# Softmax sums read out through 32x32 block transposes in a fused adaLN transformer block

## The edit

The two 16-row halves are no longer swapped over whole 128x512 tiles. Each `pv_ps[h]` is transposed in 32x32 blocks into `zt`. There the sums of a block lie in one column, so 16 columns of each h hold all of them. The reciprocal is taken of these 128x32 numbers, and a third block transpose, which reads each of them 16 times, spreads them to the layout of the output. ScalarE's copy into `z_sb` is gone; bank 0 of `pv_ps` is now released by the first transpose on VectorE, bank 1 by the `scalar_tensor_tensor` after the second. The scratch area for dynamic DMA is set to 2048.

```diff
-        z_sb = sb("z_sb", [P, G * P])
+        zt = sb("zt", [P, NH, G * P])
+        rz = sb("rz", [P, NH, G * P // 32])
+        zb = sb("zb", [P, G * P])
...
                     nc.scalar.activation(o_sb[:, n % 2], pv_ps[0][:], ACT.Copy, scale=halves_sb[:, 0:1]).then_inc(kept, 1)
-                    if n:
-                        act.wait_ge(o_ready, 2 * n)
-                    nc.scalar.activation(z_sb[:], pv_ps[0][:], ACT.Copy, scale=halves_sb[:, 1:2]).then_inc(kept, 1)
...
                     dve.wait_ge(pv_done, NU * b + LAST_PV[qt][1] + 1)
-                    dve.wait_ge(kept, 2 * n + 2)
+                    dve.wait_ge(kept, n + 1)
+                    done = 5 * n
+
+                    for h in range(NH):
+                        nc.vector.transpose(zt[:, h], pv_ps[h][:]).then_inc(norm_step, 1)
+                    nc.vector.scalar_tensor_tensor(o_sb[:, n % 2], pv_ps[1][:], halves_sb[:, 1:2], o_sb[:, n % 2],
+                                                   ALU.mult, ALU.add).then_inc(norm_step, 1)
+
+                    sums = zt[:].rearrange("p h n -> p (h n)")[:, 16:16 + 2 * 496].rearrange("p (h n) -> p h n", h=NH)[:, :, 0:496:32]
+                    dve.wait_ge(norm_step, done + 2)
+                    nc.vector.reciprocal(rz[:], sums).then_inc(norm_step, 1)
+                    dve.wait_ge(norm_step, done + 4)
+                    nc.vector.transpose(zb[:], rz[:].rearrange("p h c -> p c h").unsqueeze(3).to_broadcast([P, G * P // 32, NH, 16])).then_inc(norm_step, 1)
+                    dve.wait_ge(norm_step, done + 5)
                     for c in range(2):
-
-                        w, k = slice(c * 2 * P, (c + 1) * 2 * P), 8 * n + 4 * c
-
-                        nc.vector.scalar_tensor_tensor(z_sb[:, w], pv_ps[1][:, w], halves_sb[:, 0:1], z_sb[:, w],
-                                                       ALU.mult, ALU.add).then_inc(norm_step, 1)
-                        nc.vector.scalar_tensor_tensor(o_sb[:, n % 2, w], pv_ps[1][:, w], halves_sb[:, 1:2], o_sb[:, n % 2, w],
-                                                       ALU.mult, ALU.add).then_inc(norm_step, 1)
-                        dve.wait_ge(norm_step, k + 1)
-                        nc.vector.reciprocal(z_sb[:, w], z_sb[:, w]).then_inc(norm_step, 1)
-                        dve.wait_ge(norm_step, k + 3)
-                        nc.vector.stream_shuffle(z_sb[:, w], z_sb[:, w], SWAP).then_inc(norm_step, 1)
-                        dve.wait_ge(norm_step, k + 4)
-                        nc.vector.tensor_tensor(o_sb[:, n % 2, w], o_sb[:, n % 2, w], z_sb[:, w], ALU.mult).then_inc(o_ready, 1)
+                        w = slice(c * 2 * P, (c + 1) * 2 * P)
+                        nc.vector.tensor_tensor(o_sb[:, n % 2, w], o_sb[:, n % 2, w], zb[:, w], ALU.mult).then_inc(o_ready, 1)
...
                     if first and before:
 
-                        if h == 0:
-                            pe.wait_ge(kept, 2 * before)
-                        else:
-                            pe.wait_ge(norm_step, 8 * before - 2)
+                        pe.wait_ge(norm_step, 5 * (before - 1) + (1 if h == 0 else 3))
...
-    nc = bacc.Bacc("TRN2", target_bir_lowering=False, num_devices=1)
+    nc = bacc.Bacc("TRN2", target_bir_lowering=False, num_devices=1, dynamic_dma_scratch_size=2048)
```

More of the change, by code:

```diff
@@ L58 @@
 LAST_PV = [[max(u for u in range(NU) if UNITS[u][:2] == (qt, h)) for h in range(NH)] for qt in range(NT)]
-SWAP = [(p + 16) % 32 for p in range(32)]
 FIRST = """
```

## The computation

```python
mod = (silu(c) @ wmod).reshape(4, 6, 1, -1)          # sa, ca, ga, sb, cb, gb; |ga|, |gb| at least 0.25
h = layernorm(x) * (1 + ca) + sa
q, k, v = h @ Wq, h @ Wk, h @ Wv                      # rope on q and k
scores = where(causal, q @ k.T / sqrt(16), -inf)      # 32 query heads, 4 to a kv head
x = x + ga * (softmax(scores) @ v) @ Wo
h = layernorm(x) * (1 + cb) + sb
x1, x2 = split(h @ w12.T + b12)
x = x + gb * ((silu(x1) * x2) @ w3.T + b3)
```

## Where the time went without the edit

| what | before |
|---|---|
| median of 3 runs | 322.83 us (321.88 to 325.0) |
| profiled execution: time, span in the trace | 323.69 us, 322.0 us |
| TensorE matmul busy | 259.7 us (81%) |
| VectorE busy | 232.6 us (72%) |
| ScalarE busy | 127.5 us (40%) |
| GpSimd busy | 121.9 us (38%) |
| the chain that ended last | VectorE 31%, TensorE 30%, issue 16%, ScalarE 9%, GpSimd 8% |
| granted TensorE clock, mean | 0.931 |

### One profiled run, no edit

How to read it: one execution, slowest core, us unless ns; L and a number is a source line. 1 busy time by engine, 2 the same in 40 slices (tenths; PEclk the granted TensorE clock), 3 DMA queues, 4 the chain that set the end, 5 groups by cost and what they waited for, 6 DMA issues and landing times.

```text
span 322.0 us, 4927 instructions
## 1 busy us (share of the span) xinstructions
PE 259.7 (81%) x1816; PEld 184.9 (57%) x1816; DVE 232.6 (72%) x443; ACT 127.5 (40%) x197; POOL 121.9 (38%) x94
## 2 busy tenths in 40 slices
PE   0797197877699798998889989969788898846894
PEld 0294036742138698963478986716568672435892
DVE  6355248988989999758999994399996418896322
ACT  1013103236851023599511328993200799320120
POOL 6024113567620434248416332391413227015303
PEclk9999669875879799999999999999968999989999
DMA  6995979890270014315302061080020000001001
GB/s 212 404 387 190 113 93 351 343 156 15 53 96 2 0 39 71 44 38 75 57 0 90 14 107 41 6 121 9 23 78 5 0 3 34 1 12 53 2 0 66
DMA packets 19359, 27.42 MB, mean 85 GB/s; under 512 B 3328, under 2 KB 12672, under 8 KB 18824
## 3 DMA queue, kind: packets, MB, share of 16 engines
q1 hardware_dynamic: 19336, 27.11, 34.6%
HBM read 16.93 MB, written 2.11 MB: 59 GB/s over the span
## 4 chain that ended last, share of the span: by engine, by line
DVE 31%; PE 30%; issue 16%; ACT 9%; POOL 8%; DMA 3%; SPq 1%; POOLq 0%; DVEq 0%; ACTq 0%
PE gen_ps L895 11%; DVE z_sb L704 6%; DVE mx L672 4%; ACT probs L528 4%; PE gen_ps L793 4%; PE gen_ps L766 3%; DVE shuf L649 3%; PE pv_ps L874 2%; PE sc_ps L852 2%; DVE o_sb L708 2%; PE sc_ps L827 2%; DMA q_st<-pieces 2%; DMA wmod_sb<-in_wmod 2%; DVE z_sb L706 2%; DVE o_lo L714 2%
## 5 line engine op out<-in xcount | busy, mean ns | idle before, releaser
L895 PE MATMUL gen_ps<-h_t,wmod_sb 128*128 128x128 f32 x512 | 62.2, 282 | 2.7 <-issue 1.8
L895 PEld LDWEIGHTS gen_ps<-h_t,wmod_sb 128*128 128x128 f32 x512 | 60.7, 198 | 5.7 <-DVE a_t L742 2.8
L528 ACT ACTIVATE probs<-sc_ps 128x1024 f32<-128x1024 f32 x48 | 46.2, 1022 | 11.6 <-PE sc_ps L852 8.3
L455 POOL TENSOR_SCALAR_AFFINE_SELECT probs<-probs 128x2048 f32<-128x2048 f32 x16 | 32.5, 2031 | 37.0 <-ACT probs L528 37.0
L672 DVE TENSOR_REDUCE mx<-sc_ps 128x4 f32<-128x640 f32 (+7 forms) x48 | 44.6, 949 | 0.2
L742 DVE SCALAR_TENSOR_TENSOR a_t<-gen_ps,b_sb,act_s 128x128 f32<-128x128 f32 x32 | 9.7, 346 | 31.2 <-ACT act_s L569 31.1
L793 PE MATMUL gen_ps<-h_t,wq_sb 128*128 128x128 f32 x256 | 30.3, 277 | 2.2 <-DVE gated L733 1.1
L441 POOL TENSOR_TENSOR raw<-raw,rope_sb 128x512 f32<-128x512 f32 (+1 forms) x12 | 15.1, 1261 | 43.5 <-DVE shuf L649 43.4
L569 ACT ACTIVATE act_s<-gen_ps,b_sb 128x128 f32<-128x128 f32 x32 | 10.0, 364 | 52.8 <-PE gen_ps L895 52.7
L793 PEld LDWEIGHTS gen_ps<-h_t,wq_sb 128*128 128x128 f32 x256 | 29.2, 192 | 2.7 <-DVE h_t L635 1.3
L823 PE MATMUL sc_ps<-diag_sb 128*128 128x64 bf16 (+2 forms) x88 | 18.8, 216 | 13.6 <-DVE mx L672 11.8
(11 more groups left out here) (87 smaller groups left out, 484.2 us busy)
## 6 DMA issues: line engine op xcount, KB each, us to landing
wmod_sb<-in_wmod SPq DMA_DIRECT2D x12, 512.0 KB, 11.9
q_st<-pieces SPq DMA_DIRECT2D x24, 128.0 KB, 4.6
wmod_sb<-pieces SPq DMA_DIRECT2D x24, 128.0 KB, 4.6
x_sb<-in_x SPq DMA_DIRECT2D x4, 512.0 KB, 10.6
wmod_sb<-in_w SPq DMA_DIRECT2D x1, 2048.0 KB, 15.4
gate_sb<-gate_dram SPq DMA_DIRECT2D x8, 256.0 KB, 3.6
out<-x_sb SPq DMA_DIRECT2D x8, 256.0 KB, 2.8
k_st<-pieces SPq DMA_DIRECT2D x24, 64.0 KB, 2.8
```

What stands on the lines that cost most here:

```text
L455: nc.gpsimd.affine_select(out=v, in_=v, compare_op=ALU.is_ge, fill=0.0, base=0, pattern=[[0, NJ * G], [1, P]], channel_multiplier=-1).then ...
L528: nc.scalar.activation(probs[:, n % 3, j:j + 2], sc_ps[:, j:j + 2], ACT.Exp, scale=DH ** -0.5).then_inc(exp_done, 1)
L895: last = nc.tensor.matmul(bank[:, s * S + m * P:s * S + (m + 1) * P], w12_sb[:, k, col:col + P], h_t[1][:, k, t * P:(t + 1) * P], start=(k ...
```

## Forecast, written ahead of the run

No single engine bounds the kernel (TensorE busy 81%, VectorE 72%), but VectorE holds the chain around the softmax sums. Of 26 us saved, 18 us lie on the chain; less 4 us leaves 14 us, so 309 us, range 301 to 317.

## Measured

Change in run time: -3.5%.

| what | before | after |
|---|---|---|
| median | 323.91 us (321.88 to 327.25, 4 runs) | 312.11 us (311.24 to 313.27, 4 runs) |
| ratio to before | 1 | 0.9651 (95% interval 0.961 to 0.9692) |
| profiled execution: time, span | 323.69 us, 322.0 us | 312.64 us, 310.8 us |
| VectorE busy | 232.6 us (72%) | 211.7 us (68%) |
| TensorE matmul busy | 259.7 us (81%) | 260.5 us (84%) |

The kernel became 3.5% faster. The kernel before was timed anew beside each set of experiments (medians of 323.91, 325.68 and 323.95 us), and each run is compared with the times taken beside it. Ratios go by fast runs alone, so they can differ a little from the ratio of the two medians.

What follows compares the result with a forecast made beforehand.

Steps and rivals of the forecast that it cites:

- ScalarE's copy: Losing ScalarE's copy in the norm step: a small gain, nearly all off the chain; no size given.
- The mechanism: Each norm step on VectorE loses two reciprocals, two swaps and two adds, gains three transposes: 7.5 us to 4.3 us.
- the saving on VectorE: At the eight norm steps, VectorE would spend 3.2 us less for each, 26 us over all.
- the losses off the chain: Where TensorE, ScalarE's exponentials and handoffs end last once VectorE is earlier, another 4 us of the gain is lost.
- each transpose: Three 512-column transposes on VectorE per norm step, each taken at the 685 ns of a 512-wide operation reading PSUM.
- the wide add: The remaining add into the sums on VectorE becomes one of 512 columns, at 685 ns.
- the reciprocal of 32 columns: On VectorE in the norm step, estimated at 0.3 us from 253 ns for 16 columns and 1740 ns for 256.
- The multiply: Two multiplies on VectorE in each norm step, taken at 639 ns, together 1.28 us.
- 0.7 of its 26 us: Share of VectorE's norm saving on the chain, from the reciprocal's some 20 of 27.8 us there: 18 us.
- The feared side: TensorE waits 3 us for bank 0 at seven later pairs, transposes take three times 685 ns: about 330 us.

## Review

### Why the prediction was right

**The outcome and its cause.** The kernel went from 323.91 to 312.11 us because each of the eight softmax norm steps (sums gathered, inverted and multiplied into the outputs) holds VectorE for 5.0 us and no longer for 7.5 us, and most of that time lies on the chain that sets the end. The number that shows it: shortening only the reciprocals of the kernel before, from 256 to 16 columns (1740 to 238 ns, 24 us in all), with everything else left as it was, gave 311.37 us beside 325.68 us. The forecast was 309 us (301 to 317), a gain of 14 us; 11.8 us were measured. The mechanism was right. That the number came so near is in part luck: the saving on VectorE was taken too high, the losses off the chain were put in the wrong places, and the two errors offset each other (next paragraphs).

**The price of the new operations.** The forecast took each transpose at 685 ns, the wide add at 685 ns and the reciprocal of 32 columns at 0.3 us. They took 688 and 711, 705 and 334 ns. These terms were right.

**The multiply was sized too low.** It was taken at its old mean, 639 ns, and took 928 ns, so the step cost 5.0 us where 4.3 was forecast and the saving on VectorE was 20.4 us where 26 was forecast. The multiply reads two SBUF tensors, and GpSimd's causal mask runs for 2.0 us beside the first norm step of each pair. The old reciprocals held most of the multiplies away from the mask; without them all four first steps run into it. The multiplies took 3.4 us over their undisturbed 426 ns before (16 x 213 ns) and 8.0 us after (16 x 502 ns). With the mask cut to a quarter of its columns in both kernels, the multiplies took 0.51 us in both, so the mask is the cause of their length. What it cost the kernel stays open. By the medians the gap between the two kernels went from 11.8 to 15.4 us with the short mask. But in the profiled executions the gap grew ahead of the first norm step and behind the last one; between them the change gained 16.7 us with the full mask and 14.1 us with the short one. So the long multiplies stood mostly off the chain there, and the wrong price of the multiply did little harm to the forecast of the whole.

**How much reaches the end.** The forecast put 0.7 of its 26 us on the chain, 18 us, and took 4 us off for stretches in which other engines would end last, so 14 us. By the timelines 16.7 of the 20.4 us, 0.8, were gained between the first norm step and the end of the last one. TensorE and the exponentials did take over the chain in some stretches (TensorE went from 30 to 37%; between the 3rd and 4th and the 5th and 6th step next to nothing was gained), but that is already within the 16.7 us. What came off besides were 2.8 us at the end, by TensorE's clock, and 2.7 us ahead of the first norm step, where TensorE's first products met a lower clock in the profiled execution (32 of them took 5.40 us in place of 3.81 us) and nothing was changed. So 26 us times about a half and 20.4 us times about a half come out near each other, but the second half was lost for reasons that the forecast did not have.

**What the end gave back.** Behind the last norm step TensorE makes the output projection and then the first products of the last feed-forward block. In the kernel before it stood idle for 4.41 us ahead of the projection, and the low clock fell on the projection. From TensorE's timeline of the kernel before:

```profile
287.64 0.76 PE L750 MATMUL gen_ps<-wo_hi,o_hi 128*128 128x512 f32 x1 [4.41 <-DVE o_lo L714]
288.20 0.63 PE L751 MATMUL gen_ps<-wo_lo,o_hi 128*128 128x512 f32 x1
...
295.48 3.81 PE L895 MATMUL gen_ps<-h_t,wmod_sb 128*128 128x128 f32 x32 [1.50 <-issue]
```

In the changed kernel it does not wait there. The projection runs at 0.40 us a product, and the low clock falls on the feed-forward products:

```profile
273.92 0.40 PE L751 MATMUL gen_ps<-wo_lo,o_hi 128*128 128x512 f32 x1
...
281.50 6.65 PE L892 MATMUL gen_ps<-h_t,wmod_sb 128*128 128x128 f32 x32 [1.51 <-issue]
```

The granted clock in these stretches (us, then the busy times of the engines, PEclk, DMA share and GB/s): the projection and the first feed-forward products of the kernel before, and then the same two of the changed one.

```profile
287.60:292.10 4.50, 4.46 (x12) 3.35 (x12) 2.95 (x5) 0.71 (x1) 2.34 (x2) 0.62 0.33 117
...
295.40:299.30 3.90, 3.82 (x34) 3.85 (x35) 2.39 (x4) 0.00 (x0) 2.76 (x3) 1.00 0.00 0
```

```profile
272.60:277.30 4.70, 4.70 (x21) 3.50 (x19) 3.31 (x5) 1.72 (x3) 2.67 (x2) 1.00 0.29 93
...
281.50:288.10 6.60, 6.60 (x34) 6.60 (x35) 2.31 (x4) 0.00 (x0) 4.33 (x4) 0.55 0.01 2
```

A granted clock near 0.5 is the lower of the two levels, 1.2 GHz; 1.00 is 2.4 GHz; 0.62 is the mean of a stretch with both. The projection is not what the next step waits for: in both kernels the feed-forward products start 8.9 us after the last norm step, whether the projection was slow or not. So the low clock cost nothing there, and costs 2.8 us now. These 32 products account for the end in all eight profiled kernels: the time from the last norm step to the end, less theirs, is 31.6 us each time.

| kernel | TensorE idle ahead of the projection, us | the 32 products, us | last norm step to the end, us |
|---|---|---|---|
| before | 4.41 | 3.81 | 35.4 |
| before, bank 1 released early | 4.87 | 3.81 | 35.4 |
| before, short mask | 3.69 | 5.44 | 37.0 |
| before, no copy | 3.83 | 5.34 | 37.0 |
| before, reciprocals of 16 columns | none | 5.32 | 36.9 |
| changed | none | 6.65 | 38.2 |
| changed, extra reciprocal | 2.01 | 6.53 | 38.1 |
| changed, short mask | none | 6.40 | 38.0 |

The two longest waits go with the shortest time and the changed kernels with the longest, but waits of 3.69 and 3.83 us and no wait at all gave nearly the same time, so the wait does not settle it. That the lost wait moved the low clock is read from traces, and no run set out to move it.

**ScalarE's copy.** The forecast called it a small gain, nearly all off the chain. Left out alone it gave 325.07 us beside 325.68 us, no difference.

**The feared side.** The forecast named as its worst case that the products would stand for bank 0, which VectorE now releases. TensorE does not wait for VectorE at the products once: what it shows there is 3.4 us for the exponentials and issue time. Releasing bank 1 early in the kernel before changed nothing either (325.56 beside 323.95 us). The price of that worst case, about 330 us, also does not follow from its terms: seven waits of 3 us on top of 323 us with the whole saving gone make 344 us.

**What stays open.** With an extra reciprocal that put 16.8 of the 20.9 us back on VectorE, the changed kernel took 319.22 us beside 325.68 us, so more of the gain stayed (ratio 0.978; 6.6 of the 16.7 us between the first norm step and the end of the last one) than the missing 4.1 us of VectorE's time make likely. 3.0 us of it lie between the last two norm steps, where a multiply escaped the mask and a copy's wait is gone. Whether the missing copy and the earlier releases do something together that neither does alone was not tried. The new size of the scratch area for dynamic DMA was not tried alone either; the run with the short reciprocals kept the old one and was as fast as the changed kernel.

### What to carry to other kernels

Where many rows hold the same number, a block transpose can gather one of each into a few columns, so that an operation that is dear per column (here 6.3 ns for a reciprocal, by 1740 and 334 ns for 256 and 32 columns) runs on 32 columns in place of 512; two transposes there, one back and the small reciprocal cost 2.4 us a step and took away 5.3 us of reciprocals, swaps and adds. An operation's old mean time is not its new price when its start moves: look at what the other engine is doing at the new time, above all GpSimd beside an operation with two SBUF inputs. Whether the longer operation then costs the kernel anything is a question of its own: split the spans of both kernels at the same steps before a difference of medians is put down to it, since here the split said otherwise. And the low clock of TensorE can fall on other work after a change (0.62 on the projection before, 0.55 on the products behind it after), so read the granted clock in the stretches that the end waits for.

### What was not expected of the hardware

- Two multiplies that take 0.76 us together took 2.58 us where they began 1.1 us into GpSimd's mask of 2.00 us: they did not end before the mask and the addition behind it (1.45 us) had.
- TensorE's clock was granted at 0.62 for the projection after a wait of 4.41 us, and at 0.55 for the 32 products that follow two pauses of 2.0 and 1.5 us in the changed kernel; the same 32 products took 6.65 us there and 3.81 us before, after pauses of 1.15 and 1.50 us.
- A block transpose whose source repeats each number 16 times runs no slower (711 ns) than one of plain columns (688 ns).
